# Ordering the kept tokens by an indirect write and a load, with another prologue and other places for the side work

### Which function is being tuned?

```python
scores = jnp.einsum('bnf,fo->bn', inputs, score_proj)
_, top_idx = jax.lax.top_k(scores, k)                     # k = 375
sel_feat = jnp.take_along_axis(inputs, top_idx[:, :, None], axis=1)
gate = jax.nn.sigmoid(sel_scores)[:, :, None]
h = sel_feat * gate
h = h + attn(_layernorm(h))        # 8 heads, width 8, relative position bias
# ffn: product keys give a top 16 of 4096 rows for each head and token;
# key and value are weighted sums of rows of two tables
k = jnp.einsum('bnhk,bnhkd->bnhd', kv_scores, keys_table[ind])
v = jnp.einsum('bnhk,bnhkd->bnhd', kv_scores, values_table[ind])
# causal attention over (q, k, v), then Wo
h = h + ffn(_layernorm(h))
```

### What was edited?

The ranks are written as integers; six indirect DMAs write the gated tokens to the rows of a tensor in HBM that the ranks name, and SyncE loads the first 375 rows as `h1`. The one-hot comparisons, the products and the copy are gone. In the prologue and in batch 0's first attention, scores and transposed probabilities alternate between two banks each. Constants that the first steps do not read are made after the first product of the scores, and the waits for weights stand with the work that reads them. The first two gather units of batch 0 go from the prologue into the dense slots of batch 0. The numbers that place side work in slots are others.

```diff
-    s += [("G", ("hot", t), 1.2) for t in range(XT)]
-    s += [("T", ("pick", it), 1.31, ("hot", XT - 1)) for it in range(NT)] + [("A", ("h1",), .3)]
+    s += [("G", ("put", t), 1.3) for t in range(XT)]
...
-                s += [("T", ("qk", g, n), (.4, .4, .16)[n % NT] + (.65 if n > 1 else 0.), *((("p", g, n - 1), ("pt_lo", g, n - 2)) if n else (("k", g),)))]
+                free = [("k", g)] if n < back else [("p", g, n - 1)] * (not deep) + [("pt_lo", g, n - 2)]
+                s += [("T", ("qk", g, n), (.4, .4, .16)[n % NT] + (.65 if n > 1 else 0.), *free)]
...
-AHEAD = 17
-LATE = {"T": 0, "A": 3, "V": 0}
+AHEAD = 16
+LATE = {"T": 0, "A": 4, "V": 1}
...
-    lanes += [("fetch", 0, FETCH_LATE, *FETCH_SLOTS[0])]
+    lanes += [("fetch", 0, FETCH, 0, FETCH_SLOTS[0][1]) if kind == "first" else ("fetch", 0, FETCH_LATE, *FETCH_SLOTS[0])]
...
-BACK_SLOTS = ((39, 66), (75, 98), (95, 107), (121, 131), (134, 165), (173, 191), (11, 40), (19, 29))
-KEEP_SLOTS = ((38, 49), (40, 69))
-FRONT_SLOTS = ((72, 73), (122, 191), (19, 75))
-TOP_SLOTS = ((76, 191), (0, 59))
-FETCH_SLOTS = ((6, 138), (124, 188))
+BACK_SLOTS = ((39, 66), (80, 103), (82, 97), (121, 131), (137, 168), (169, 185), (9, 48), (18, 40))
+KEEP_SLOTS = ((35, 43), (12, 17))
+FRONT_SLOTS = ((55, 56), (102, 171), (8, 64))
+TOP_SLOTS = ((70, 191), (0, 32))
+FETCH_SLOTS = ((8, 138), (124, 189))
...
-    lanes = [("front", 0, FRONT), ("top", 0, topk_steps(0)), ("front", 1, front_part(0)), ("front", 1, front_part(1)), ("fetch", 0, FETCH_EARLY)]
+    deep = select_steps(deep=True)
+    lanes = [("front", 0, deep), ("top", 0, topk_steps(0)), ("front", 1, front_part(0)), ("front", 1, deep[PARTS[1]:PARTS[2]])]
...
+        def in_prologue(b, gr):
+            return b == 0 or (b == 1 and gr == 0)
+        def qk_bank(b, gr, n):
+            return s_bank[0] if in_prologue(b, gr) and n % 2 else fa
+        def pt_bank(b, gr, n):
+            return s_bank[1] if in_prologue(b, gr) and n % 2 else fb
+        def pv_banks(b, gr):
+            return (kv_bank, s_bank[2]) if in_prologue(b, gr) else fa2
...
+            def load_h1(b):
+                sp.wait_ge(ranked_put, 16 * XT * (b + 1))
+                after(sp, "front", "V", "h2", b=b - 1)
+                sp.dma_start(h1[:, :, :], ranked[0:PICKED, :].rearrange("(t p) f -> p t f", p=TP)).then_inc(h1_loaded, 16)
...
                 if kind != "first":
                     store(b - 1)
-
+                if kind in ("first", "mid"):
+                    load_h1(b + 2)
+
+            load_h1(0)
             load_x(1)
+            load_h1(1)
...
-            def hot_(b, t):
-                after_alone(pool, "front", "V", "ranks", b=b)
+            def put(b, t):
                 if t == 0:
-                    after_alone(pool, "front", "T", "pv_end", 1, b=b - 1)
-                g.tensor_scalar(hot[:, t, :], ranks_row[:, :], rank[:, t:t + 1], None, ALU.is_equal).then_inc(fG, 1)
+                    pool.wait_ge(*reached("front", "V", "ranks", b=b))
+                    pool.wait_ge(*reached("front", "G", "xg", b=b))
+                    wait(pool, h1_loaded, 16 * b)
+                g.indirect_dma_start(out=ranked[:, :], out_offset=bass.IndirectOffsetOnAxis(ap=rank[:, t:t + 1], axis=0),
+                                     in_=xg[:, t, :], in_offset=None).then_inc(ranked_put, 16)
...
-            def pick(b, it):
-                if it == 0:
-                    pe.wait_ge(*reached("front", "G", "hot", XT - 1, b=b))
-                for t in range(XT):
-                    last = mm(fa[0:TP, it * DIM:it * DIM + DIM], hot[:, t, it * TP:it * TP + TP], xg[:, t, :], start=(t == 0), stop=(t == XT - 1))
-                last.then_inc(fT, 1)
...
                 if n == 0:
                     pe.wait_ge(*reached("front", "V", "k", gr, b=b))
-                else:
+                elif not in_prologue(b, gr):
                     pe.wait_ge(*reached("front", "A", "p", gr, n - 1, b=b))
...
-            def h1_(b):
-                act.wait_ge(*reached("front", "T", "pick", NT - 1, b=b))
-                after(act, "front", "V", "h2", b=b - 1)
-                copy(h1[:, :, :], fa[0:TP, 0:NT * DIM].rearrange("p (t f) -> p t f", t=NT), fA)
...
                 if i == 1:
-                    dve.wait_ge(*reached("front", "A", "h1", b=b))
+                    dve.wait_ge(h1_loaded, 16 * (b + 1))
```

More of the change, by code:

```diff
@@ L53, in last_unit, with select_steps @@
     return max(n for n in range(UNITS) if UNIT[n][0] // 4 == g)
-def select_steps():
+def select_steps(deep=False):
+    back = 2 if deep else 1
     s = [("G", ("score_mul",), 1.), ("V", ("score",), .5), ("A", ("eneg",), .25), ("T", ("rowbc",), .66, ("score",)),
@@ L69, in select_steps @@
             if n < 12:
-                s += [("T", ("qk", g, n), (.4, .4, .16)[n % NT] + (.65 if n > 1 else 0.), *((("p", g, n - 1), ("pt_lo", g, n - 2)) if n else (("k", g),)))]
+                free = [("k", g)] if n < back else [("p", g, n - 1)] * (not deep) + [("pt_lo", g, n - 2)]
+                s += [("T", ("qk", g, n), (.4, .4, .16)[n % NT] + (.65 if n > 1 else 0.), *free)]
             if n:
-                s += [("T", ("pt", g, n - 1), .33, ("p", g, n - 1), ("pt_lo", g, n - 2))]
+                s += [("T", ("pt", g, n - 1), .33, ("p", g, n - 1), ("pt_lo", g, n - 1 - back))]
             if n < 12:
@@ L174, in order @@
     return [step[1] for step in steps if step[0] == engine]
-SEQ = {thread: {e: order(steps, e) for e in "TVAG"} for thread, steps in (("front", FRONT), ("top", TOP), ("back", BACK), ("fetch", FETCH))}
+SEQ = {thread: {e: [name for name in order(steps, e) if name[0] != "put"] for e in "TVAG"} for thread, steps in (("front", FRONT), ("top", TOP), ("back", BACK), ("fetch", FETCH))}
 COUNT = {(t, e): {name: i + 1 for i, name in enumerate(SEQ[t][e])} for t in SEQ for e in "TVAG"}
@@ L279, in prologue_order @@
         free[engine] = start + cost
-        end[thread, engine, name, batch] = start + cost + (LAG[engine] if name[0] != "rows" else LANDING)
+        end[thread, engine, name, batch] = start + cost + {"rows": LANDING, "put": 2 * LANDING}.get(name[0], LAG[engine])
         line.append((thread, engine, name, batch))
@@ L402, in timeline_of @@
             busy[e] += cost
-            end[key[0], e, name, batch] = done + (LAG[e] if name[0] != "rows" else LANDING if name[2] % HALF == HALF - 1 else 0.)
+            end[key[0], e, name, batch] = done + (2 * LANDING if name[0] == "put" else LAG[e] if name[0] != "rows" else LANDING if name[2] % HALF == HALF - 1 else 0.)
             slot = max(at_dense[e if e != "G" else "T"] - 1, 0)
@@ L438, in build_kernel @@
         ties = sb("ties", [TP, 11 * TP], BF16)
-        ranks_row = sb("ranks_row", [TP, PICKED])
         is_lo = sb("is_lo", [128, 2])
@@ L455, in build_kernel @@
         small = sb("small", [TP, 64])
-        score, eneg, den, gate, rank = (small[:, 6 * i:6 * i + 6] for i in range(5))
+        score, eneg, den, gate = (small[:, 6 * i:6 * i + 6] for i in range(4))
+        rank = sb("rank", [TP, XT], mybir.dt.uint32)
+        ranked = nc.dram_tensor("ranked", (TOKENS, DIM), F32, kind="Internal").ap()
         attn = sb("attn", [128, 2250])
-        hot = attn[0:TP, :].rearrange("p (t r) -> p t r", t=XT)
         q_hi, qT, k_hi, kT = (attn[:, 0:750].bitcast(F16)[:, i * PICKED:(i + 1) * PICKED] for i in range(4))
@@ L546, in build_kernel @@
         kv_copied = sem("kv_copied")
-        x_loaded, stored = sem("x_loaded"), sem("stored")
-        weights_loaded, bias_loaded, hankel_loaded = sem("weights_loaded"), sem("bias_loaded"), sem("hankel_loaded")
+        x_loaded, stored, ranked_put, h1_loaded = sem("x_loaded"), sem("stored"), sem("ranked_put"), sem("h1_loaded")
+        weights_loaded, first_loaded, hankel_loaded = sem("weights_loaded"), sem("first_loaded"), sem("hankel_loaded")
         table_loaded = [sem(f"table_loaded{i}") for i in range(len(SUMMED))]
@@ L552, in build_kernel @@
         heads_scaled, split_ready = sem("heads_scaled"), sem("split_ready")
-        CONSTS = 23 + 7 + 2 * (TOPK - 1) + len(FETCHED)
+        FIRST_CONSTS = 11
+        CONSTS = 22 + 7 + 2 * (TOPK - 1) + len(FETCHED)
         def reached(thread, engine, *step, b):
@@ L605, in build_kernel @@
         N_TABLE = 8 * 16
-        N_WEIGHTS = 16 * 18
+        N_WEIGHTS = 16 * 16
+        N_FIRST = 16 * 2
         first_batch, last_batch = 0, BATCH - 1
@@ L702, in made @@
                 pool.wait_ge(const_pool, n[0])
-            for m in (ident, ident16, identb, flip, causal, sel):
+            for m in (ident, flip):
                 made(g.memset(m[:], 0.0))
+            made(g.affine_select(out=ident[:, :], in_=ident[:, :], compare_op=ALU.not_equal, fill=1.0, base=0,
+                                 pattern=[[-1, 128]], channel_multiplier=1))
+            made(g.affine_select(out=flip[:, :], in_=flip[:, :], compare_op=ALU.not_equal, fill=1.0, base=-126,
+                                 pattern=[[1, 127]], channel_multiplier=1))
```

(161 more changed lines are left out.)

6 lines of the change are left out of this document (3 added, 3 removed).

### Where does the old version spend its time?

How to read it: one execution, slowest core, us unless ns; L and a number is a source line. 1 busy time by engine, 2 the same in 40 slices (tenths; PEclk the granted TensorE clock), 3 DMA queues, 4 the chain that set the end, 5 groups by cost and what they waited for, 6 DMA issues and landing times.

```text
span 4614.5 us, 74147 instructions
## 1 busy us (share of the span) xinstructions
PE 4271.4 (93%) x21782; PEld 2683.8 (58%) x21782; DVE 3953.2 (86%) x15818; ACT 3211.5 (70%) x8049; POOL 2556.0 (55%) x2788
## 2 busy tenths in 40 slices
PE   4548999999999999999999999999999999999998
PEld 3335665656566565656656565665656566565555
DVE  2458899999999999999999989999999999989874
ACT  1136777767777776767777677777767777777765
POOL 2255646566564656656465655647566564755660
PEclk9769999999999999999999999999999999999998
DMA  5010101111010111101011110101011010101110
GB/s 123 4 26 21 28 21 29 24 26 28 22 28 21 29 24 25 28 22 28 21 29 24 26 28 23 28 21 30 23 26 28 23 27 21 28 22 25 30 29 2
DMA packets 148697, 123.16 MB, mean 27 GB/s; under 512 B 114246, under 2 KB 122054, under 8 KB 148294
## 3 DMA queue, kind: packets, MB, share of 16 engines
q0 software_dynamic: 122880, 100.09, 9.2%
q1 hardware_dynamic: 25414, 18.33, 1.9%
HBM read 114.59 MB, written 1.54 MB: 25 GB/s over the span
## 4 chain that ended last, share of the span: by engine, by line
PE 68%; DVE 18%; POOL 5%; ACT 5%; issue 3%; DMA 2%; ACTq 0%; POOLq 0%; DVEq 0%
PE bank L982 32%; PE bank L988 8%; PE bank L1040 5%; DVE weight L1582 4%; POOL picked_rows L811 4%; DVE norms L1277 3%; PE bank L918 2%; PE bank L904 2%; PE bank L1057 2%; DMA picked_rows<-in_kv_table_dram,row_index 2%; PE bank L852 2%; PE bank L1041 1%; DVE attn L1345 1%; ACT weight L1177 1%; ACT picked_rows L1085 1%
## 5 line engine op out<-in xcount | busy, mean ns | idle before, releaser
L982 PE MATMUL bank<-weight,table 128*128 128x375 f32 x6144 | 2495.9, 489 | 98.9 <-DVE weight L1582 90.9
L1177 ACT ACTIVATE weight<-bank,shift 128x375 f32<-128x375 f32 x3072 | 1750.2, 574 | 759.7 <-PE bank L988 745.3
L811 POOL DMA_INDIRECT picked_rows<-in_kv_table_dram,row_index x1536 | 1880.5, 1224 | 620.4 <-issue 408.6
L1582 DVE SCALAR_TENSOR_TENSOR weight<-bank,weight 128x375 f32<-128x375 f32 x3072 | 1659.1, 543 | 286.0 <-ACT weight L1177 246.0
L982 PEld LDWEIGHTS bank<-weight,table 128*128 128x128 f32 x6144 | 1073.8, 193 | 501.7 <-DVE weight L1582 298.3
L988 PE MATMUL bank<-halves,sel 128*128 128x375 f16 x3072 | 1005.5, 327 | 34.5 <-ACT halves L1085 34.5
L1085 ACT ACTIVATE picked_rows<-picked_rows,wkn 125x128 f32<-125x128 f32 x1536 | 528.1, 399 | 66.9 <-DMA picked_rows<-in_kv_table_dram,row_index 65.1
L988 PEld LDWEIGHTS bank<-halves,sel 128*128 128x128 f16 x3072 | 320.2, 104 | 295.5 <-issue 75.1
L776 POOL TENSOR_TENSOR cand<-top 125x68 f32<-125x68 f32 (+6 forms) x672 | 162.7, 263 | 385.1 <-DVE top L1417 339.8
L788 POOL TENSOR_TENSOR sims<-sims,off 125x384 f32<-125x384 f32 x96 | 82.2, 856 | 528.7 <-DVE off L1468 528.7
L1085 ACT ACTIVATE attn<-bank 125x375 f16<-125x375 f32 (+1 forms) x448 | 217.6, 486 | 162.2 <-PE bank L918 126.2
(11 more groups left out here) (192 smaller groups left out, 6437.7 us busy)
## 6 DMA issues: line engine op xcount, KB each, us to landing
picked_rows<-in_kv_table_dram,row_index POOLq DMA_INDIRECT x1536, 3.4
table<-in_kv_table_dram SPq DMA_DIRECT2D x48, 256.0 KB, 18.0
xin<-in_x_dram SPq DMA_DIRECT2D x16, 187.5 KB
out_dram<-result SPq DMA_DIRECT2D x16, 93.8 KB
hankel<-kvT SPq DMA_DIRECT2D x8, 61.5 KB
w_pk<-in_L_ffn_Wq_pk_dram SPq DMA_DIRECT2D x1, 128.0 KB
w_q<-in_L_ffn_Wq_dram SPq DMA_DIRECT2D x1, 128.0 KB
w_o<-in_L_ffn_Wo_dram SPq DMA_DIRECT2D x1, 128.0 KB
```

The lines of the kernel that those rows point to most:

```text
L811: g.indirect_dma_start(out=picked_rows[:, k, :], out_offset=None, in_=kv_table[:, :], in_offset=bass.IndirectOffsetOnAxis(ap=row_index[:, ...
L982: mm(kv_bank[:, 0:PICKED], t, weight[:, u % 4, :], start=(tile == 0), stop=(tile == PER_HEAD - 1)).then_inc(pair_sums, 1)
L1177: nc.scalar.activation(weight[:, u % 4, :], score_bank(u)[:, 0:PICKED], ACT.Exp, bias=shift[:, :]).then_inc(pair_exps, 1)
L1582: V.scalar_tensor_tensor(out=weight[:, u % 4, :], in0=score_bank(u)[:, 0:PICKED], scalar=0.0, in1=weight[:, u % 4, :], op0=ALU.is_ge, op1= ...
```

### What were the times without the change?

| what | value |
|---|---|
| time, median of 3 runs | 4614.48 us (4613.48 to 4618.74) |
| the profiled execution: time, span | 4616.23 us, 4614.5 us |
| busy share of the span: PE, DVE, ACT, POOL | 93%, 86%, 70%, 55% |
| chain that ended last: PE, DVE, POOL, ACT | 68%, 18%, 5%, 5% |
| busy in the 280 us from 1240 us on: PE, DVE, ACT, POOL | 271.45, 256.01, 208.20, 166.42 us |
| first matmul of the dense slots (line 988) starts at | 310.4 us |
| one one-hot comparison on GpSimd (line 761), median | 1220 ns, 96 of them |
| one gather on GpSimd (line 811), mean | 1224 ns, 1536 of them |
| one table load, 256 KB, median from issue to landing | 18.0 us, 48 of them |

### What was predicted before the run?

TensorE was taken to set the pace in steady batches, VectorE close behind. From 4614 us, 49 for the batches and 25 for an earlier dense start were subtracted, giving 4540 us, range 4485 to 4600.

### Did it help?

About level: a run takes 0.15% less time than it did.

The kernel with the change takes 4607.82 us, median of 20 runs, against 4614.47 us before, also 20 runs. The ratio is 0.9985, 95% interval 0.9978 to 0.9992: faster by 0.15%, a difference that can be measured and is a tenth of what was forecast. The profiled execution took 4605.52 us, its span is 4603.8 us.

A forecast was written before the change was run, and what follows sets the result against it.

The forecast's parts named there:

- the steady batches: Batches after the prologue, paced by TensorE: removing the one-hot products, 4.1 us each, gains 3.5 us a batch.
- the second bank: Prologue attention: two banks shorten three steps from 11.2 to about 8.5 us, some 35 us over 36 steps.
- the gathers that moved into batch 0: Early gathers, ending the prologue at 304 to 310 us, leave its path; batch 0 must hold 32 more.
- The late load: Prologue, SyncE: ordered tokens loaded behind the tables land near 95 us, not 52, giving back about 43 us.
- constants made later: Prologue: constants come later and leave its path, about 10 us gained.
- the second bank saves little: Slower case, prologue attention: steps bound by TensorE itself; one of four conditions for about 4635 us; chance of slower 0.12.
- a way to end slower: Late landing shifts prologue 43 us, bank saves little, GpSimd lags in batch 0, TensorE waits for VectorE: about 4635 us; slower 0.12.
- the 25 us of the prologue: Prologue's net gain: dense work starts near 285 us instead of 310.4, 25 us earlier.
- The 49 us: Total gain counted at 3.5 us a batch over the fourteen batches after the prologue.

### Why the prediction missed

Forecast were 4540 us, with a range of 4485 to 4600; measured were 4607.8, a gain of 7 us and not of 75. The main cause: the prologue and the two batches behind it lost 31 us where a gain of 25 was expected, and that ate most of the 43 us that the steady batches gained. Two steps of the forecast failed there: the second bank was to give 35 us and gave about 2, and the gathers that moved into batch 0 were counted at nothing there and cost 27 us.

The late load was foreseen and sized right. The prediction said that the ordered tokens, loaded behind the tables on SyncE, would land near 95 us and cost about 43. They landed at 97.8, 45.7 us after the one-hot products of the kernel before had ended. With that one load issued ahead of the tables and nothing else changed the kernel took 4550.4 us: this alone is worth 57 us. It is more than 45.7 because without the wait the ordered tokens are there at 41.8 us, 10.3 us ahead of the old products' end at 52.1. That fits the 10 us that the prediction counted for constants made later: the first indirect write starts at 24.6 us, where the first comparison of the kernel before started at 36.9 (what the constants alone gave was not separated). In the kernel with the change these 10 us were lost behind the load.

The step that failed by most is the second bank: three attention steps were to go from 11.2 to about 8.5 us, "some 35 us over 36 steps" (twelve times the difference is 32, and no row was given for the 8.5). Three steps went from 11.17 to 10.99 us, about 2 us in all. The banks removed a wait that was not the last one. The timeline of TensorE in the kernel before (start, length, what, with the wait in brackets) has its wait at the value products, probabilities times values (line 887), and none at the score product (line 904), which was to gain from the bank:

```profile
80.77 0.46 PE L887 MATMUL bank<-vtok,attn 125*125 125x16 f16 x3 [1.25 <-DVE attn L1345]
81.08 0.46 PE L889 MATMUL bank<-vtok,attn 125*125 125x8 f16 x3
81.47 0.57 PE L904 MATMUL bank<-attn 24*125 24x375 f16 x1
```

With the second bank the value products of step n-2 still stood ahead of the score product of step n in TensorE's list, and they waited 1.16 us in each step for ScalarE to copy and VectorE to split the transposed probabilities. With the two exchanged in TensorE's list, and the score product's signal behind both, three steps took 8.4 us, almost the 8.5 that was forecast, and the kernel took 4582.1 us, 26 less. So the size fits a change that the diff does not make: it freed the buffers and left the order. Whether the exchange pays without the second bank was not tried. The prediction had named "the second bank saves little" as a way to end slower, but because TensorE itself would bind the steps; it was waiting.

The second step that failed is the gathers. Taking them out of the prologue was counted as a gain (the 25 us of the prologue hold some 23 for it: 35 and 10, less 43, leave 2), with 32 more gathers in batch 0 as a remark and as a way to end slower, but without a price in the sum. With the gathers put back the prologue grew by 21.3 us, and batches 0 and 1 shrank by 27.0: the kernel took 4599.6 us, 8 less. So the gain in the prologue was about right, and the cost behind it was larger. At 1.51 us a gather on GpSimd the 32 are 48 us. GpSimd ran late at the end of batch 0 and the start of batch 1; ScalarE, which keeps its order, then waited 4.14 and 9.94 us for gathered rows while TensorE needed its next copy, and TensorE stood still for 16.3 us.

One gain of the prologue has no term in the prediction. The late tokens, less the second bank and the gathers, would have it end 22 us later (45.7 - 2.2 - 21.3); it ended 7.4 us later. In the chain of the kernel before, the ordering of batch 1's tokens, six comparisons and the products, stands in the prologue too, from 188.9 to 204.7 us:

```profile
188.93 3.65 POOL attn L761 x3
...
196.91 7.83 PE bank L852 x36
```

After the change no step of that ordering is in the chain. That these 15.8 us are the missing 15 was not tried.

The steady batches came out as forecast, 3.6 us each against 3.5, but by luck and not for the reason given. The 49 us were counted over fourteen batches; twelve of them gained, 43 us, and the other two are batches 0 and 1. The prediction took 3.5 us as the part of the products' 4.1 us of TensorE time that would show. With the products gone and the old places kept, only 1.0 us a batch showed (268.8 against 269.8); with the new places and the products kept, 1.25 (268.6); with both, 3.6 (266.2). The prediction gave the new places no term at all. A busy share of 97% did not mean that a microsecond less work is a microsecond less time. It stayed at 96 to 97% with the products and without them. Without the products and with the old places TensorE stood idle for 10.4 us a batch, against 8.8 before; which waits took the rest of the 4.1 us is open.

The queue behaves as the Trainium skill has it (DMA: Bandwidth & Descriptors, Queues, rings and completion order): each DMA engine takes the descriptors of a ring in their order. The trace agrees: the same load took 24.55 us to land behind the tables and 3.4 us ahead of them.

The load ahead of the tables, the exchange in TensorE's list and the gathers put back were each tried alone. Whether their gains add up was not tried.

### What carries over to other kernels?

A small load that starts a chain is best issued ahead of bulk loads on the same queue; here, behind them, the chain started when the bulk was through. A second buffer gave nothing here until the engine's list let the next step pass the one that waits: read the list, and the wait that ends last in it, before pricing the buffer. Work that is moved out of a prologue needs a price where it goes, on the engine that is to hold it and on every in-order engine that waits for its result.

### What did the runs show of the hardware that was not expected?

The granted clock of the page is no guide in the first part of the prologue: the trace of the kernel after holds no record of the clock before 221.4 us. Windows of the kernel after, with the clock third from the end, and the transposes of line 955 there and between 1400 and 3800 us, where the column says 0.99 (duration least, median, most, in ns):

```profile
100.00:210.00 110.00, 71.40 (x298) 50.87 (x298) 32.84 (x70) 28.38 (x79) 1.82 (x3) 1.00 0.00 0
262.00:316.00 54.00, 34.86 (x143) 24.68 (x143) 26.74 (x104) 15.00 (x42) 22.90 (x26) 0.50 0.08 18
```

```profile
L955 PE MATMUL bank<-ident,attn x72: 415/417/571, 111.9 to 200.3; 125*125 125x125 f32 x72
```

```profile
L955 PE MATMUL bank<-ident,attn x36: 415/417/571, 274.8 to 313.8; 125*125 125x125 f32 x36
```

```profile
L955 PE MATMUL bank<-ident,attn x648: 270/272/372, 1437.3 to 3784.1; 125*125 125x125 f32 x162
```

At 0.50 (1.2 GHz), after TensorE had been busy for 0.89 of the 40 us from 222 to 262 us, a transpose took 417 ns; at 0.99 (2.4 GHz) 272 ns. Between 100 and 210 us the column says 1.00, but the transposes took 417 ns there too, so that stretch ran at the lower level, after TensorE had done nothing from 20 to 100 us. The attention of the prologue runs at the lower level throughout. The Trainium skill (TensorE: Matmul & The Clock Gate, What's actually happening) has the throttled state as the default, released by activity. That fits the durations and not the column.
